# The closing layer norm of a graph and expert kernel: W2 and b2 copied without their means, and the last three halves normalised by a sum of squares

### What does this kernel compute?

```python
def gnn(x, adj, weight, bias):
    a = adj.astype(x.dtype)
    x1 = a @ x / jnp.sum(a, axis=1, keepdims=True)
    return jnp.concatenate([x1, x], axis=1) @ weight + bias

def ffn(x, Wr, br, W1, b1, W2, b2, gamma, beta):      # x: 1 x 4096 x 128, E = 8, F = 256
    ...                                               # routing: the two best experts, top_w
    h = gelu(jnp.einsum('nd,edf->enf', xf, W1) + b1[:, None, :], approximate=False)
    y = jnp.einsum('enf,efd->end', h, W2) + b2[:, None, :]
    out = jnp.einsum('ne,end->nd', w_dense, y)
    mu, var = mean(out + x), var(out + x)             # over the 128 features
    return (out + x - mu) * rsqrt(var + 1e-5) * gamma + beta

x = x + gnn(layernorm(x), adj, weight, bias)
x = x + ffn(layernorm(x)[None], Wr, br, W1, b1, W2, b2, gamma, beta)[0]
```

### Which lines change?

The mean over the features is taken out ahead: each row of W2, copied for a chosen expert, has its mean subtracted, and so has the combined b2. The means of W2's rows are summed by VectorE between two `low_part` calls, and the copy becomes four instructions in place of two. `xs`, the other part of the skip term, is normalised already. The first 13 halves keep `bn_stats` and `bn_aggr`. The last three halves (`LEAN = 13` on) are written into `wide`, whose 129th column holds sqrt(128 * 1e-5); ScalarE squares the 129 columns and adds them up, GpSimd takes the power of the sum directly, and VectorE multiplies by sqrt(128) and gamma without waiting for statistics. The last tile's product has a bank of its own, and the last half is added tile by tile. GpSimd and ScalarE no longer form the result of half 13. Every half is stored by four transfers of 32 partitions, two tiles together (1 KB per row pair, 32 KB each), once both tiles are there; of the last two halves ScalarE's queue issues two of the four.

```diff
...
@@ -38,6 +38,7 @@
     HALVED = T - 3
     E4, E8 = 4, 8
     SLOTS = 16
+    LEAN = 2 * NF - 3
     TURNS = 8
     DW = 2 * D + 1
     W1_HI, W1_LO = (1, 2, 4, 4), (3, 5)
@@ -117,6 +118,10 @@
                     .rearrange("p (t d) -> p t d", t=tiles) for s in range(2)]
         skip, ysum, centred = slots(3, 0, TC), slots(3, 2, 2), slots(3, 3, 2)
         result = [slots(4, s, 2) for s in range(2)]
+        wide = [sb(f"wide{h}", [P, 2, D + 1]) for h in range(2)]
+        squares = sb("squares", [P, 6, D + 1])
+        w2_mean = sb("w2_mean", [P, HC])
+        b2_mean = sb("b2_mean", [P, 1])
         bn6c = [sb(f"bn6c{h}", [P, 2, 6]) for h in range(2)]
         mv3 = [sb(f"mv3_{h}", [P, 2, 2]) for h in range(2)]
         var3 = [sb(f"var3_{h}", [P, 2]) for h in range(2)]
@@ -129,6 +134,7 @@
         p_bg = bank[0][:, 0:P]
         p_col, p_logit, p_b1 = bank[7][:, 0:1], bank[6][:, 0:E], bank[7][:, P:P + E * NC]
         p_wr_mean, p_x2_turned, p_share = bank[7][:, 2 * P:2 * P + E], bank[1][:, 0:P], bank[2][:, 0:E]
+        p_y_last = bank[0][:, 0:P]
         p_y = [[bank[4 + 2 * s + h][:, 0:2 * P] for h in range(2)] for s in range(2)]
 
         def p_lin(t, part):
@@ -218,18 +224,23 @@
         rstd3_done = sem("rstd3_done")
         centred_done = sem("centred_done")
         result_done = sem("result_done")
-        pool_result_done = sem("pool_result_done")
-        scaled_3 = sem("scaled_3")
+        squared = sem("squared")
+        wide_set = sem("wide_set")
         stored = [[sem(f"stored{s}_{h}") for h in range(2)] for s in range(2)]
 
         x_q = x.rearrange("(q b a e) f -> b q a (e f)", q=Q, a=L, e=E8)
-        out_t = out.rearrange("(q b a e) f -> b e q a f", q=Q, a=L, e=E8)
+        out_h = out.rearrange("(q b a i t) f -> b i q a t f", q=Q, a=L, i=E8 // 2, t=2)
         adj_v = adj.rearrange("(m b c e) (q s) -> b e q c m s", m=Q, c=L, e=E8, q=Q)
 
         block = ctx.enter_context(nc.Block())
 
         def load_x(queue, b, q):
             queue.dma_start(x_res[L * q:L * q + L, b * E8:(b + 1) * E8, :], x_q[b, q]).then_inc(x_in[b], 16)
+
+        def store(queue, p, q):
+            s, h = p // 2 % 2, p % 2
+            queue.dma_start(out_h[2 * p // E8, p % (E8 // 2), q], result[s][h][L * q:L * q + L, :, :])\
+                 .then_inc(stored[s][h], 16)
 
         @block.sync
         def _(sp):
@@ -249,16 +260,12 @@
             sp.dma_start(beta_all[:, :], beta.partition_broadcast(P)).then_inc(norm_in, 16)
             sp.dma_start(gamma_all[:, :], gamma.partition_broadcast(P)).then_inc(norm_in, 16)
             for p in range(2 * NF):
-                s, h = p // 2 % 2, p % 2
-                for t in range(2):
-                    if p == 2 * NF - 3:
-                        sp.wait_ge(pool_result_done, t + 1)
-                    else:
-                        sp.wait_ge(result_done, 2 * p + t + 1 - (2 if p > 2 * NF - 3 else 0))
-                    sp.dma_start(out_t[(2 * p + t) // E8, (2 * p + t) % E8], result[s][h][:, t, :]).then_inc(stored[s][h], 16)
+                sp.wait_ge(result_done, 2 * p + 2)
+                for q in range(Q if p < 2 * NF - 2 else Q // 2):
+                    store(sp, p, q)
             for s in range(2):
                 for h in range(2):
-                    sp.wait_ge(stored[s][h], 16 * NF)
+                    sp.wait_ge(stored[s][h], 16 * Q * NF // 2)
 
         @block.scalar
         def _(act):
@@ -330,13 +337,18 @@
                     act.activation(hid[f % 2][k][:, part], bank[k][:, part], ACT.Gelu,
                                    bias=b1_sel[:, k // NC, k % NC:k % NC + 1]).then_inc(gelu_done, 1)
 
-            f = NF - 2
-            act.wait_ge(rstd3_done, 2 * NF - 2)
-            act.wait_ge(centred_done, TC * NF - TC)
-            act.wait_ge(stored[f % 2][1], f // 2 * 32)
-            for t in range(2):
-                act.activation(result[f % 2][1][:, t, :], centred[1][:, t, :], ACT.Copy, scale=rstd3[1][:, t:t + 1])\
-                   .then_inc(scaled_3, 1)
+
+            act.wait_ge(wide_set, 1)
+            for p in range(LEAN, 2 * NF):
+                act.wait_ge(rstd3_done, p - 1)
+                for t in range(2):
+                    act.wait_ge(ysum_done, p + 1 + (t if p == 2 * NF - 1 else 0))
+                    act.activation(squares[:, 2 * (p - LEAN) + t, :], wide[p % 2][:, t, :], ACT.Square, accum_out=var3[p % 2][:, t:t + 1])\
+                       .then_inc(squared, 1)
+            for p in (2 * NF - 2, 2 * NF - 1):
+                act.wait_ge(result_done, 2 * p + 2)
+                for q in range(Q // 2, Q):
+                    store(act, p, q)
 
         @block.gpsimd
         def _(pool):
@@ -442,6 +454,9 @@
                 pool.tensor_tensor(rstd3[h][:, :], var3[h][:, :], neg_half[:, 0:2], ALU.pow)\
                     .then_inc(rstd3_done, 1)
 
+            for h in range(2):
+                set_wide = pool.memset(wide[h][:, :, D:D + 1], math.sqrt(D * EPS))
+            set_wide.then_inc(wide_set, 1)
             pool.wait_ge(sel_done, 1)
             skips(0)
             pool.wait_ge(norm2_done, T)
@@ -451,13 +466,12 @@
             add_beta(1)
             for f in range(NF):
                 for h in range(2):
-                    rstds(2 * f + h, h)
-                    if f == NF - 2 and h == 1:
-                        for t in range(2):
-                            pool.wait_ge(scaled_3, t + 1)
-                            pool.tensor_tensor(result[f % 2][h][:, t, :], result[f % 2][h][:, t, :],
-                                               x_res[:, f * TC + 2 + t, :], ALU.add)\
-                                .then_inc(pool_result_done, 1)
+                    p = 2 * f + h
+                    if p < LEAN:
+                        rstds(p, h)
+                    else:
+                        pool.wait_ge(squared, 2 * (p - LEAN) + 2)
+                        pool.tensor_tensor(rstd3[h][:, :], var3[h][:, :], neg_half[:, 0:2], ALU.pow).then_inc(rstd3_done, 1)
                 if f + 2 < NF:
                     pool.wait_ge(ysum_done, 2 * f + 2)
                     skips(f + 2)
@@ -693,21 +707,31 @@
                                   w1_hi[:, k * F:k * F + F].bitcast(F32), ALU.subtract).then_inc(w1_ready, 1)
                 dve.tensor_copy(b1_sel[:, k, :], b1_all[:, bass.ds(chosen[k] * NC, NC)]).then_inc(b1_ready, 1)
             low_part(NF - 2)
+            dve.wait_ge(w2_in, 16)
+            for k in range(TOPK):
+                means = dve.reduce_sum(w2_mean[:, NC * k:NC * k + NC], w2_all[:, bass.ds(chosen[k] * NC, NC), :], AX.X)
+            link(means)
+            link(dve.tensor_scalar(w2_mean[:, :], w2_mean[:, :], 1.0 / D, None, ALU.mult))
             low_part(NF - 1)
             dve.wait_ge(top_exp_done, 1)
             link(dve.reduce_sum(row(SUM_3, 1), row(EXP_3, TOPK), AX.X))
             link(dve.reciprocal(row(INV_SUM_3, 1), row(SUM_3, 1)))
             link(dve.tensor_scalar(row(TOP_WEIGHTS, TOPK), row(EXP_3, TOPK), row(INV_SUM_3, 1), None, ALU.mult))
-            dve.wait_ge(w2_in, 16)
+
             for k in range(TOPK):
-                w2 = dve.tensor_scalar(w2_sel[:, NC * k:NC * k + NC, :], w2_all[:, bass.ds(chosen[k] * NC, NC), :],
-                                       route[:, TOP_WEIGHTS, k:k + 1], None, ALU.mult)
+                for c in range(NC):
+                    w2 = dve.tensor_scalar(w2_sel[:, NC * k + c, :], w2_all[:, bass.ds(chosen[k] * NC + c, 1), :].squeeze(1),
+                                           w2_mean[:, NC * k + c:NC * k + c + 1], route[:, TOP_WEIGHTS, k:k + 1],
+                                           ALU.subtract, ALU.mult)
             w2.then_inc(w2_ready, 1)
             dve.wait_ge(b2_in, 16)
             link(dve.tensor_scalar(b2_sel[:, :], b2_all[:, bass.ds(chosen[0] * D, D)], route[:, TOP_WEIGHTS, 0:1], None,
                                    ALU.mult))
-            dve.scalar_tensor_tensor(b2_sel[:, :], b2_all[:, bass.ds(chosen[1] * D, D)], route[:, TOP_WEIGHTS, 1:2],
-                                     b2_sel[:, :], ALU.mult, ALU.add).then_inc(sel_done, 1)
+            link(dve.scalar_tensor_tensor(b2_sel[:, :], b2_all[:, bass.ds(chosen[1] * D, D)], route[:, TOP_WEIGHTS, 1:2],
+                                          b2_sel[:, :], ALU.mult, ALU.add))
+            link(dve.reduce_sum(b2_mean[:, :], b2_sel[:, :], AX.X))
+            link(dve.tensor_scalar(b2_mean[:, :], b2_mean[:, :], 1.0 / D, None, ALU.mult))
+            dve.tensor_scalar(b2_sel[:, :], b2_sel[:, :], b2_mean[:, :], None, ALU.subtract).then_inc(sel_done, 1)
 
             def add_up(f, h):
                 dve.wait_ge(y_mm_done, f * TC + 2 * h + 2)
@@ -731,7 +755,7 @@
                 dve.wait_ge(centred_done, f * 4 + 2 * h + 2)
                 dve.wait_ge(beta_added, f + 1)
                 if f >= 2:
-                    dve.wait_ge(stored[f % 2][h], f // 2 * 32)
+                    dve.wait_ge(stored[f % 2][h], f // 2 * 16 * Q)
```

(75 more changed lines are left out.)

### Where does the old version spend its time?

The page is one execution under the profiler, slowest core; times in us unless marked ns, Lnnn a source line. Parts: engine busy times, 40 slices in busy tenths (PEclk is TensorE's granted clock), DMA queues, the critical chain, the costliest instruction groups (busy, mean ns, idle before and its releaser), DMA issues.

```text
span 238.7 us, 4618 instructions
## 1 busy us (share of the span) xinstructions
PE 203.6 (85%) x1568; PEld 174.8 (73%) x1568; DVE 167.7 (70%) x636; ACT 45.6 (19%) x102; POOL 163.0 (68%) x303
## 2 busy tenths in 40 slices
PE   0786884999999999999976788888999999999960
PEld 0564762888888888888865666666877999999960
DVE  0599998248778778576446566489557599888892
ACT  2044652000001010000100100010119433344320
POOL 7999999999977878764999511113103977766661
PEclk9999998899999999999999999999999999999996
DMA  7999999999999999999999999999895011111112
GB/s 150 230 159 107 104 105 107 105 105 107 105 107 105 105 106 106 106 106 106 105 105 106 106 105 104 106 101 98 59 303 161 0 38 46 44 32 46 44 53 59
DMA packets 28779, 24.17 MB, mean 101 GB/s; under 512 B 5059, under 2 KB 27604, under 8 KB 28756
## 3 DMA queue, kind: packets, MB, share of 16 engines
q0 software_dynamic: 21312, 16.79, 77.0%
q1 hardware_dynamic: 6896, 6.69, 9.2%
q10 hardware_dynamic: 548, 0.41, 0.7%
HBM read 72.10 MB, written 2.10 MB: 311 GB/s over the span
## 4 chain that ended last, share of the span: by engine, by line
PE 34%; DMA 32%; DVE 17%; POOL 9%; issue 3%; ACT 1%; DVEq 1%; POOLq 0%
DMA adj_home<-in_adj_dram 32%; PE bank L828 15%; PE bank L909 10%; POOL adj_home L356 4%; DVE y_parts L533 4%; POOL adj_home L352 3%; DVE turned_home L504 3%; DVE x_res L535 3%; PE bank L879 2%; PE bank L882 2%; PE bank L880 2%; DVE bn L472 2%; DVE adj_home L735 1%; POOL rstd L408 1%; DVE mv L475 1%
## 5 line engine op out<-in xcount | busy, mean ns | idle before, releaser
L828 PE MATMUL bank<-y_parts,turned_home 128*128 128x257 f16 x1024 | 121.2, 276 | 13.9 <-DVE turned_home L504 10.4
L828 PEld LDWEIGHTS bank<-y_parts,turned_home 128*128 128x128 fp8e4 x1024 | 100.2, 99 | 31.6 <-issue 11.8
L356 POOL DMA_DIRECT2D adj_home<-in_adj_dram x116 | 64.0, 558 | 0.9 <-POOLq L944 0.9
L504 DVE STREAM_TRANSPOSE turned_home<-adj_home 128x256 uint32<-128x256 uint32 x127 | 48.4, 418 | 22.7 <-DMA adj_home<-in_adj_dram 22.5
L406 POOL TENSOR_TENSOR var<-mv,eps_const 128x1 f32<-128x1 f32 x31 | 5.9, 191 | 42.1 <-DVE mv L563 42.1
L909 PEld LDWEIGHTS bank<-adj_home,turned_home 128*128 128x128 f32 x256 | 30.4, 192 | 0.9
L909 PE MATMUL bank<-adj_home,turned_home 128*128 128x128 f32 x256 | 30.7, 275 | 0.0
L292 ACT ACTIVATE xn_hi<-bank 128x512 fp32r<-128x512 f32 x7 | 4.2, 598 | 127.4 <-PE bank L808 127.4
L322 ACT ACTIVATE turned_home<-bank,b_sel 128x512 f32<-128x512 f32 x28 | 18.4, 693 | 19.6 <-PE bank L882 19.5
L788 PE MATMUL bank<-wg,xs 128*128 128x256 f32 x64 | 17.5, 420 | 5.2 <-DVE x_res L535 4.0
L408 POOL TENSOR_TENSOR rstd<-var,neg_half 128x1 f32<-128x1 f32 x31 | 17.3, 557 | 2.4
(11 more groups left out here) (129 smaller groups left out, 233.5 us busy)
## 6 DMA issues: line engine op xcount, KB each, us to landing
adj_home<-in_adj_dram POOLq DMA_DIRECT2D x116, 128.0 KB, 25.2
out_dram<-adj_home SPq DMA_DIRECT2D x32, 64.0 KB
x_res<-in_x_dram SPq DMA_DIRECT2D x14, 128.0 KB, 6.6
adj_home<-in_adj_dram POOLq DMA_DIRECT2D x16, 64.0 KB, 42.2
adj_home<-in_L_ffn_W_dram SPq DMA_DIRECT2D x1, 1024.0 KB, 5.4
adj_home<-in_adj_dram POOLq DMA_DIRECT2D x16, 32.0 KB, 40.2
adj_home<-in_L_ffn_b_dram SPq DMA_DIRECT2D x1, 512.0 KB, 8.8
x_res<-in_x_dram ACTq DMA_DIRECT2D x2, 128.0 KB, 3.3
```

Of the source, the lines that this page charges most:

```text
L356: pool.dma_start(adj_8[s][L * q:L * q + L, :, :], adj_v[i // E8, i % E8, q]).then_inc(adj_in[s], 16)
L504: dve.transpose(adj_t[i % TURNS][:, c // P:(c + QP) // P, :, :].rearrange("p w r e -> p w (r e)").bitcast(U32) .rearrange("p w (m c) -> p ...
L828: mm = pe.matmul(p_agg[i % 4], adj_t[i % TURNS][:, t // E4, :, t % E4], y_parts[:, t, :], start=(t == 0), stop=(t == T - 1))
```

### How long did it take before?

| | us |
|---|---|
| time, median of 3 runs | 241.11 (240.71 to 242.44) |
| the profiled execution: its time, its span | 240.55, 238.7 |
| busy in the span: PE, DVE, POOL, ACT | 203.6, 167.7, 163.0, 45.6 |
| L909 output products, 256 of them | 30.7 |
| L735 results on DVE, mean of one | 0.585 |
| L442 power on POOL, mean of one (16) | 0.700 |
| L726 centring on DVE, mean of one (32) | 0.392 |
| stores out_dram<-adj_home, issued by SP | 32 of 64 KB |

### Did it help?

Run time stayed within half a per cent, down by 0.48%.

The changed kernel takes 240.27 us (median of 19 runs, 239.94 to 241.42) against 241.44 us before in the same comparison (19 runs, 240.58 to 242.93): a ratio of 0.9952, 95% interval 0.9940 to 0.9964, or about 1.2 us. The profiled execution of after took 240.71 us with a span of 238.9 us, no shorter than the 238.7 of before. That is no contradiction: in this one execution the stream of `adj` ran 1.3 us later, so the first output product starts at 186.66 in place of 185.33. The two profiles have to be compared from there on.

What follows compares the result with a forecast made beforehand. TensorE was taken to set the pace through the output products, then the last half's chain and the stores; 0.8 us from chain and issues plus 0.3 from smaller last transfers gave 1.1 us gained: 240.0 us, range 238.8 to 241.3.

Steps and rivals of the forecast that it cites:

- The time: Whole kernel: 240.0 us, range 238.8 to 241.3, 1.1 us gained; within 1% of before at chance 0.85.
- The start: Before the output products: added VectorE work on W2 delays 0.7 to 1.1 us within 1.5 us of slack; TensorE unaffected.
- b2: At the start: b2 and GpSimd's skip terms come about 1.5 us later, which the following halves absorb.
- The chain behind the last product: From last product to last result: addition, square with sum, power, two results and handovers take 2.8 us, not 3.73.
- A square with its sum: In the last tile's chain behind the last product: about 0.55 us, where a plain ScalarE scaling took 0.35.
- The stores and the path to the end: After the last result at about 233.6: last issue out at about 234.7, landing 3.2 us later or slightly less.
- the three terms: At the end: chain and issues together save 0.8 us, smaller last transfers 0.3, last issue to end takes 3.2.
- The landing: From the last store issue to the end: 3.2 us, the same or slightly shorter with 1 KB rows.
- The risk that was named: At the start: W2 lands late for VectorE, copies slip past 185.33, TensorE idles, extra issues eat the rest; 242.5 us.

### Why the prediction held, and which of its steps failed

**The main cause.** This program ends when its last engine has drained, and that is a race of two: GpSimd, whose closing drain ends 4.66 us after its last power, and SyncE, which drains when the last store has landed. The change moved both. The last power starts 1.20 us behind the last output product in place of 2.38, since the last three halves need a square and a sum in place of `bn_stats`, `bn_aggr` and an addition of eps, and since the last tile is added by itself (with the last half added whole 0.43 us of the gain is gone in the profile); GpSimd's drain thereby ends 1.18 us earlier. The stores by 32 partitions and the earlier results together brought SyncE's drain from 7.58 to 6.06 us behind the last product (the stores alone to 6.53). The later of the two ends, GpSimd's drain, went from 7.74 to 6.56, and the time fell by 1.17 us (241.44 to 240.27). With the new stores alone the ratio was 1.0000 (0.9987 to 1.0013), because GpSimd's drain stayed where it was. The new chain needs stores that land in time: with one transfer of 128 KB for each half the ratio was 0.9990 (0.9972 to 1.0008), and SyncE's drain ended 0.53 us after GpSimd's. With the stores of before it was 0.9968 (0.9955 to 0.9982); there the stores held the end 0.68 us past GpSimd's drain in the profile, but the interval overlaps with that of the whole change. Two idle powers added behind GpSimd's last one took the whole gain back (1.0003), though results and stores were as early as without them; with the last power left out the ratio fell to 0.9929 and the stores came last.

**The time: right.** Forecast were 240.0 us and a gain of 1.1 us; 240.27 and 1.17 were measured.

**The start: right, with a size a little high.** The prediction gave the extra VectorE work on W2 0.7 to 1.1 us of 1.5 us of slack. It took 0.62 (the copies ended 0.89 us ahead of the first output product in place of 1.51), and TensorE's way from the first output products to the last was 41.71 us in both profiles. b2 was ready 1.5 us later against the first output products, as forecast, and the halves absorbed it.

**The chain behind the last product: right in kind, near in size.** Forecast were 2.8 us from the last product to the last result; it took 2.55. A square with its sum cost 0.41 us for the last tile and not 0.55, which is 0.14 of the difference.

**The stores and the path to the end: the step that failed.** The prediction let the span follow the stores and had no term for the engines' closing drains: an earlier last result and earlier last issues worth 0.8 us, and transfers that land a little sooner worth 0.3, with 3.2 us from the last issue to the end. None of the three terms holds. The last issue came only 0.34 us earlier behind the last product (4.42 us in place of 4.76), though the issues cost what was forecast, mostly 0.42 us and 0.46 from one start to the next. What was wrong is how many stood behind the last result: SyncE issued the four of the third-last half until 234.31, stood still for 0.46 us, and began its last four at 234.77, 0.12 us after the last result; the forecast has room for little more than two. The landing was much shorter: 1.64 us from the end of the last issue to SyncE's drain, where it had been 2.8. And the end did not follow the stores at all, since GpSimd's drain ended 0.5 us after SyncE's. That the sum came out right is luck: the drain hangs on the last power, which gained 1.18 us by the shorter chain, close to the 1.1 us forecast for the chain, the issues and the landing together. The path to forecast was the start of the last power plus 5.4 us of drain; with the start as measured it gives 1.18 us, and of the stores it needs only that they land in time.

**The risk that was named** (W2 landing too late for its sum) did not come true in the profile: W2 landed 8.3 us after its issue again, 0.4 us before VectorE began to sum it.

**What stays open.** In the one profile of the new chain with the old stores the tail is 0.34 us shorter than before, but the runs give 0.4 to 1.1 us; how far the old stores' landing varies from run to run was not measured. Why GpSimd's drain takes 4.66 us after its last operation is not shown. Why transfers of 128 partitions land later than four of 32 is not settled: with one transfer of 128 KB for each half SyncE's drain came 4.0 us after the last issue, so the length of a row in memory (1 KB there too) is not the reason by itself. The DMA rows at the end of this document point to how many of the 16 DMA engines take part: 1 to 3 tenths of them were busy while the stores of 64 KB ran, up to 9 tenths with those of 32 KB. No run varied that apart from the size, nor the share of ScalarE's queue in the last stores.

### What carries over to other kernels?

Before forecasting the last few microseconds, list the closing drains of all engines and when each begins. In these eight profiles the end came 0.21 to 0.23 us after the latest of them, and a gain on one path is worth nothing while the other ends later. Here 1.28 us more on GpSimd cost 1.2 us, and 1.13 us less brought 0.55, since the stores took over 0.5 us further on. It may therefore pay to keep small last operations off an engine whose drain is long; no run here tried it. When many small stores follow each other, judge them by when they have landed and not by the number of issues: here 16 issues in place of 64 made the kernel 0.9 us slower.

### What the hardware did that was not expected

GpSimd's closing drain took 5.39 to 5.40 us in six of the eight profiles, including 0.7 us under its last power, 5.52 in one where that power took longer, and 6.69 with two powers added; counted from the end of its last operation it was 4.65 to 4.66 us in all eight, whatever was stored and from which queue. SyncE's took 13 ns, VectorE's 0.45 to 0.63 us, ScalarE's 0.15 to 0.72 us and TensorE's 2.2 us. The drains with which the same kernels begin took 7 to 10 ns on these four and 0.17 to 0.18 us on GpSimd. The Trainium skill, VectorE: DVE Perf Modes, section "The DRAIN you can't avoid", puts the boilerplate drains of a kernel's preamble and postamble at about 12 ns on all five engines. If the drains of the closing line are of that kind, SyncE's 13 ns agree with it and GpSimd's 5.4 us do not; for this kernel the measurement decides.

The new stores of 32 KB landed 1.6 us (median) after their issue, and the data moved in bursts, where the stores of before kept to some 40 to 95 GB/s. The DMA view from 234 us to 239 us, before and then after, in 40 slices (DMA is the mean busy share of the 16 DMA engines in tenths):

```profile
DMA  0022223221222232232222222222210000000000
GB/s 0 16 45 66 82 86 94 82 57 41 57 53 74 78 94 86 61 62 70 82 86 90 86 82 86 90 86 86 78 41 0 0 0 0 0 0 0 0 0 0
```

```profile
DMA  3015464746002781496055005400000000000000
GB/s 91 8 49 156 107 164 107 180 99 164 25 0 57 172 279 50 98 246 173 17 139 140 8 0 131 123 8 0 0 0 0 0 0 0 0 0 0 0 0 0
```
